# Experts layer: norm statistics between the updates of x, router products between transposes, twelve shared tiles ahead

## The diff under test

Only the experts stage is touched. Statistics of tile t - 1 and aggregation of tile t - 2 are issued behind the update of tile t, and variance and power are taken in two halves of eight tiles, each signalled by itself. The router's products of a pair of tiles are issued behind the transposes of the next pair. FIRST goes from 11 to 12.

```diff
--- before.py
+++ after.py
@@ -715,13 +715,14 @@
         block = ctx.enter_context(nc.Block())
 
         N = NT + NB
-        FIRST = 11
+        FIRST = 12
         is_tile = lambda i: i < FIRST or i >= FIRST + NB
         tile_of = lambda i: i if i < FIRST else i - NB
         block_of = lambda i: i - FIRST
         tokens = lambda i: TT if is_tile(i) else P
         gathered = wall[0:TT, 0:2 * NT * D].rearrange("p (r t d) -> p r t d", r=2, d=D)
         ROUTE = 2
+        half_of = lambda v, p: v[:, p * NT // 2:(p + 1) * NT // 2]
 
         @block.sync
         def _(sp):
@@ -771,7 +772,11 @@
             pool.tensor_copy(first[:, :], firsti[:, :]).then_inc(rank_done, 1)
             pool.tensor_copy(below[:, :], stepi[:, :]).then_inc(rank_done, 1)
             pool.memset(ones[:, :], 1.0).then_inc(rank_done, 1)
-            norm_pool(pool, n)
+            pool.memset(n["half"][:, :], -0.5).then_inc(n["half_set"], 1)
+            pool.wait_ge(n["half_set"], 1)
+            for p in range(2):
+                pool.wait_ge(n["var_done"], p + 1)
+                pool.tensor_tensor(half_of(n["rstd"], p), half_of(n["var"], p), half_of(n["half"], p), ALU.pow).then_inc(n["rstd_done"], 1)
 
             for r in range(2):
                 if r == 0:
@@ -827,7 +832,7 @@
             over_t = lambda v: v.unsqueeze(1).to_broadcast([TT, NT, E])
 
             def softmax():
-                dve.wait_ge(r_full, 1)
+                dve.wait_ge(r_full, NT // 2)
                 logits = x_bank[0:TT, 0:NT * E].rearrange("p (t e) -> p t e", e=E)
                 step(dve.tensor_reduce(mx[:, :], logits, AX.X, ALU.max))
                 dve.tensor_tensor(key[:, :, :], logits, wide(mx[:, :]), ALU.subtract).then_inc(exp_go, 1)
@@ -902,13 +907,38 @@
                 step(dve.tensor_reduce(owner[:, :], owns[:, :, :], AX.X, ALU.add))
                 dve.tensor_scalar(offset[:, :], owner[:, :], float(WE), float(-WE), ALU.mult, ALU.add).then_inc(offsets_set, 1)
 
+            def statistics(t):
+                dve.wait_ge(o_read, t + 1)
+                dve.bn_stats(out=n["stats"][:, t, :], in_=K["x"][:, t, :]).then_inc(n["stats_done"], 1)
+
+            def aggregate(t):
+                dve.wait_ge(n["stats_done"], t + 1)
+                dve.bn_aggr(out=n["mv"][:, t, :], in_=n["stats"][:, t, :]).then_inc(n["mv_done"], 1)
+
+            def variance(p):
+                dve.wait_ge(n["mv_done"], (p + 1) * NT // 2)
+                dve.tensor_scalar(half_of(n["var"], p), half_of(n["mv"][:, :, 1], p), 1e-5, None, ALU.add).then_inc(n["var_done"], 1)
+
             for t in range(NT):
                 dve.wait_ge(o_full, t + 1)
 
                 dve.scalar_tensor_tensor(out=K["x"][:, t, :], in0=d_bank[t % 4][0:TT, 0:D], scalar=K["gate_tanh"][:, 0:1],
                                          in1=K["x"][:, t, :], op0=ALU.mult, op1=ALU.add).then_inc(o_read, 1)
-            dve.wait_ge(o_read, NT)
-            norm_vector(dve, n, K["x"], xn[:, :, 0:D])
+                if t >= 1:
+                    statistics(t - 1)
+                if t >= 2:
+                    aggregate(t - 2)
+                if t == NT // 2 + 1:
+                    variance(0)
+            statistics(NT - 1)
+            aggregate(NT - 2)
+            aggregate(NT - 1)
+            variance(1)
+            for p in range(2):
+                dve.wait_ge(n["rstd_done"], p + 1)
+                for t in range(p * NT // 2, (p + 1) * NT // 2):
+                    dve.tensor_scalar(xn[:, t, 0:D], K["x"][:, t, :], n["mv"][:, t, 0:1], n["rstd"][:, t:t + 1],
+                                      ALU.subtract, ALU.mult).then_inc(n["xn_done"], 1)
 
             def x_turned(i):
                 b = block_of(i)
@@ -980,20 +1010,24 @@
                     mm = pe.matmul(d_bank[t % 4][0:TT, 0:D], K["attT"][:, i, t * TT:(t + 1) * TT], K["T_Wo"][:, i, :],
                                    start=(i == 0), stop=(i == KC - 1))
                 mm.then_inc(o_full, 1)
+            def route(g):
+                if g == 0:
+                    pe.wait_ge(wr_in, 16)
+                pe.wait_ge(t_read, g + 1)
+                for t in (2 * g, 2 * g + 1):
+                    for k in range(KC):
+                        mm = pe.matmul(x_bank[0:TT, t * E:(t + 1) * E], xnT[:, k, t * TT:(t + 1) * TT], wr[:, k, :],
+                                       start=(k == 0), stop=(k == KC - 1))
+                mm.then_inc(r_full, 1)
+
             for g in range(NT // 2):
                 pe.wait_ge(n["xn_done"], 2 * g + 2)
                 if g >= 2:
                     pe.wait_ge(t_read, g - 1)
                 transpose_tiles(pe, g_bank[g % 2], xn, g, K["ident"]).then_inc(t_full, 1)
-            pe.wait_ge(t_read, NT // 2)
-
-            def route():
-                pe.wait_ge(wr_in, 16)
-                for t in range(NT):
-                    for k in range(KC):
-                        mm = pe.matmul(x_bank[0:TT, t * E:(t + 1) * E], xnT[:, k, t * TT:(t + 1) * TT], wr[:, k, :],
-                                       start=(k == 0), stop=(k == KC - 1))
-                mm.then_inc(r_full, 1)
+                if g:
+                    route(g - 1)
+            route(NT // 2 - 1)
 
             def prefix():
 
@@ -1049,7 +1083,6 @@
                     return NR
                 return pe.value_load(offset[0:1, block_of(i):block_of(i) + 1], min_val=0, max_val=(E - 1) * WE)
 
-            route()
             pe.wait_ge(shared_in, 32)
             at = {}
             for i in range(N + 2):
```

## The computation

```python
x = x + jnp.tanh(g_xattn[0]) * _L0_xattn_ref(_layernorm(x), ctx_2048, ...)
x = x + jnp.tanh(g_ffn[0]) * _L0_ffn_ref(_layernorm(x), gate_w, w_gate_up, w_down, shared_gate_up, shared_down)
...
def _L0_ffn_ref(x, ...):             # H = 256, I = 512, E = 8, K = 2
    shared_out = (silu_and_mul(x @ shared_gate_up)) @ shared_down
    probs = softmax(x @ gate_w)      # the router
    topk_w, topk_i = lax.top_k(probs, K)
    topk_w = topk_w / sum(topk_w)
    # every token: sum over its two experts of topk_w * silu_and_mul(x @ w_gate_up[e]) @ w_down[e]
    return moe_out + shared_out
```

## Where the time went without the edit

| what | value |
|---|---|
| median of 3 runs | 3070.75 us (3070.58 to 3070.97) |
| profiled execution, its own time | 3064.5 us |
| profiled execution, span in the trace | 3062.8 us |
| TensorE (PE) busy | 2859.5 us, 93% |
| VectorE (DVE) busy | 2139.5 us, 70% |
| ScalarE (ACT) busy | 1696.9 us, 55% |
| GpSimd (POOL) busy | 1652.1 us, 54% |
| experts stage in the trace | about 746 to 1109 us |

### One profiled run, no edit

How to read it: one execution, slowest core, us unless ns; L and a number is a source line. 1 busy time by engine, 2 the same in 40 slices (tenths; PEclk the granted TensorE clock), 3 DMA queues, 4 the chain that set the end, 5 groups by cost and what they waited for, 6 DMA issues and landing times. The chain is left out here.

```text
span 3062.8 us, 59858 instructions
## 1 busy us (share of the span) xinstructions
PE 2859.5 (93%) x20910; PEld 2463.4 (80%) x20910; DVE 2139.5 (70%) x3314; ACT 1696.9 (55%) x3063; POOL 1652.1 (54%) x1795
## 2 busy tenths in 40 slices
PE   5999999998889957999999999999999999977999
PEld 3999999997546635888888888888888888866998
DVE  4888888886412263877777787777777778766554
ACT  2666666663212214667666666666666666652443
POOL 3888888885221104565555655566565565631322
PEclk8999999999889978999999999999999999997999
DMA  4554454453711121111101111011110111122000
GB/s 135 152 151 144 147 151 143 147 151 83 212 52 46 41 54 48 59 51 37 59 29 59 49 38 59 29 59 48 39 58 30 59 35 52 36 78 94 7 6 12
DMA packets 107280, 225.11 MB, mean 74 GB/s; under 512 B 32224, under 2 KB 80464, under 8 KB 102192
## 3 DMA queue, kind: packets, MB, share of 16 engines
q1 hardware_dynamic: 101888, 215.86, 23.2%
q0 software_dynamic: 3216, 8.29, 0.8%
q10 hardware_dynamic: 2112, 0.12, 0.1%
HBM read 193.24 MB, written 27.33 MB: 72 GB/s over the span
## 5 line engine op out<-in xcount | busy, mean ns | idle before, releaser
L1561 DVE TENSOR_TENSOR a_probT<-a_p,a_probT 125x448 fp32r<-125x448 f32 x768 | 459.2, 617 | 155.4 <-ACT a_probT L1494 152.3
L1494 ACT CAST a_probT<-a_p 125x448 fp32r<-125x448 f32 x768 | 396.2, 538 | 255.2 <-PE a_p L1678 250.9
L1555 DVE TENSOR_REDUCE a_mxs<-a_s 112x1 f32<-112x1500 f32 x256 | 439.8, 1718 | 96.2 <-PE a_s L1666 92.7
L1693 PE MATMUL a_o<-a_probT,a_val 125*64 125x224 f32 x3072 | 473.1, 277 | 1.7 <-DVE a_probT L1561 0.9
L1678 PE MATMUL a_p<-ident,a_prob 112*125 112x112 f32 x3072 | 438.6, 274 | 2.5 <-DVE a_probT L1561 2.3
L1678 PEld LDWEIGHTS a_p<-ident,a_prob 112*125 112x125 f32 x3072 | 387.7, 188 | 43.7 <-issue 26.7
L1487 ACT ACTIVATE a_prob<-a_s,a_mxs 112x1500 f32<-112x1500 f32 x256 | 389.8, 1523 | 15.6 <-DVE a_mxs L1555 14.5
L1693 PEld LDWEIGHTS a_o<-a_probT,a_val 125*64 125x64 f32 x3072 | 337.7, 136 | 38.0 <-issue 24.5
L442 POOL TENSOR_TENSOR l_rows_lo<-l_raw,l_rows_hi 125x512 fp32r<-125x512 f32 x192 | 273.1, 1422 | 106.0 <-ACT l_rows_hi L477 106.0
L1411 POOL TENSOR_TENSOR a_two<-a_picked 64x224 f32<-64x224 f32 x128 | 84.5, 660 | 432.9 <-DVE a_picked L1573 432.9
L445 POOL TENSOR_TENSOR l_phik_lo<-l_phif,l_phik_hi 125x512 fp32r<-125x512 f32 x192 | 297.7, 1550 | 11.9 <-ACT l_phik_hi L483 11.9
(11 more groups left out here) (304 smaller groups left out, 7349.3 us busy)
## 6 DMA issues: line engine op xcount, KB each, us to landing
l_rawT<-in_ctxT SPq DMA_DIRECT2D x32, 1500.0 KB, 6.2
a_rawT<-in_ctxT SPq DMA_DIRECT2D x32, 1500.0 KB, 6.2
l_raw<-in_ctx SPq DMA_DIRECT2D x32, 1344.0 KB
e_wall<-in_L_ffn_w_gate_up SPq DMA_DIRECT2D x8, 1024.0 KB, 14.0
W_hi<-w_out_hi SPq DMA_DIRECT2D x32, 192.0 KB, 2.4
W_lo<-w_out_lo SPq DMA_DIRECT2D x32, 192.0 KB, 2.4
l_raw<-in_ctx SPq DMA_DIRECT2D x32, 156.0 KB
e_xb<-sorted_x SPq DMA_DIRECT2D x35, 129.0 KB, 2.1
```

The costliest lines, as they stand in the source:

```text
L1494: act.copy(p_target(j, f, 0), p_source(i)).then_inc(p_hi[i], 1)
L1555: dve.tensor_reduce(mxs[:, j:j + 1], s_bank[0:TT, :, 0:GW], AX.XY, ALU.max, negate=True).then_inc(max_done, 1)
L1561: dve.tensor_tensor(p_target(j, f, 1), p_source(i), p_target(j, f, 0).bitcast(F32), ALU.subtract).then_inc(p_read[i], 1)
L1693: mm = pe.matmul(o_bank[0:2 * PW, at:at + 2 * TT], flat(val[:, ch, j, :, :]), flat(probT[j % 2][:, ch, :, :]), start=(ch == 0), stop=(ch = ...
```

## Timing with the edit

The kernel needs nearly the same time, 0.27% less.

The changed kernel took 3062.79 us in the median of 9 runs (3058.80 to 3065.89), beside 3070.78 us for the kernel before (9 runs): 8.0 us, a ratio of 0.9973 with a 95% interval of 0.9963 to 0.9983. The forecast was 3055 us, 15.5 us faster, in a range of 3047 to 3059; the time came out on the right side, with half the gain, and above the range. The changed kernel's profiled execution took 3064.87 us, its span 3063.2 us: almost the 3062.8 us of the span before, although the medians differ by 8 us. That is the first thing to explain.

What follows compares the result with a forecast made beforehand. One chain was taken to set the time, from projections, norm and router through scatter to the first sorted block; 9 (router's end) + 1.5 (clock) + 5 (twelfth tile) = 15.5 us faster, so 3055 us, range 3047 to 3059.

Steps and rivals of the forecast that it cites:

- The wait of 11.67 us in which the forecast placed the twelfth tile: TensorE before the first sorted block: the twelfth tile, 5.55 us, fits inside the wait and leaves the tail; gain about 5 us.
- Statistics between the updates: VectorE's loop of x updates: statistics move between updates, the loop stays near TensorE's pace, normalising starts 8.3 us earlier.
- Router products between the transposes: TensorE's router: products move between transposes, gaps of about 1 us go; router ends about 9 us earlier, perhaps 1.5 more.
- The rival in which the clock stays full through the router: TensorE's router: a full clock halves its 11.77 us, giving about 3048 us; no chance of its own stated.
- Softmax, ranks and scatter unchanged behind the router: Chain behind the router: softmax, ranks and scatter follow unchanged, with no gain or loss of their own.
- The tail gives back perhaps 0.5 us: End of the experts stage: gathers have one tile less to hide under, giving back perhaps 0.5 us.

## Review

### Why the prediction was half right

The main cause: while GpSimd scatters the tokens, TensorE's signals reach ScalarE and VectorE up to 14 us late, and this delays the shared-expert tiles that run ahead of the sorted blocks, so that TensorE comes to the first block later than the block's tokens, before the change as after it. The wait of 11.67 us in which the forecast placed the twelfth tile is therefore absent in six of the seven traces with the scatter, among them one of the two of the unaltered kernel before. With the scatter replaced by plain transfers from SyncE, in the tokens' own order and so without the sorting, no tile was held up and the kernel took 3044.0 us, 0.9908 (0.9894 to 0.9922) of the kernel before, where the changed kernel with its scatter took 0.9973. The changed kernel's trace accounts for that: three waits of TensorE, 15.2 us in all, and 5.4 us more for the products behind them at a granted clock below 1.00 (0.50 from 836 to 840 us) make 20.6 us, and the first block started 20.2 us sooner without the scatter.

Positions below count from the first projection of the experts stage.

- Statistics between the updates, normalising about 8.3 us sooner: right. It starts 17.8 us into the stage instead of 25.7, 8.0 us sooner, and the loop of updates keeps TensorE's pace.
- Router products between the transposes, the router's end 9 to 10.5 us sooner (of which 1.5 us, worked out from no row, for a clock that might fall later): this term was too large. It ended 10.4 us sooner in the first pair of traces, one of either kernel (34.6 against 44.9 us), but a second trace of the kernel before has 41.9, and the changed kernel's two traces have 34.6 and 37.0: 5 to 7 us sooner. From the start of normalising to the router's end it took 19.2 and 16.2 us before the change and 16.8 and 18.5 after it, so moving the products shows no gain of its own. The clock goes with this: in the second trace of the kernel before it was 1.00 from 776 to 780 us, and in the changed kernel's second trace 0.50 from 768 to 788 us. The rival in which the clock stays full through the router didn't happen; the 3048 us given for it would be 3049 by halving the router's 11.77 us.
- Softmax, ranks and scatter unchanged behind the router: right. From the router's end to the reading of the sorted tokens it took 70.1 and 69.2 us before, 68.6 and 68.0 after.
- TensorE waits 11.67 us for the first block, so that a twelfth tile of 5.55 us fits inside that wait for a gain of 5: this is the step that failed. The twelfth tile alone, put into the kernel before, gave nothing, 1.0002 (0.9994 to 1.0011). A second trace of the unaltered kernel shows no wait for the first block at all; TensorE had been held up 9.16 us by one late signal alone, and began the first block 125.9 us into the stage instead of 119.6. The one trace that the forecast rested on came from an execution without late signals.
- The gain that is left is that of norm and router: without the twelfth tile they took 0.9977 (0.9966 to 0.9987) of the kernel before, about 7 us, where the whole change in the same session had 0.9982. In that kernel's trace TensorE's first tile (36.5 against 41.7 us in the second trace of the kernel before), the last scatter's issue (103.4 against 108.4), the last late signal (107.8 against 113.0) and the first block (120.9 against 125.9) all come about 5 us sooner, so the traces don't tell whether the gain comes through the tiles' sooner start or through the scatter's sooner end.
- The tail gives back perhaps 0.5 us: right in kind, too small. Behind the first block the stage took 237.7 us with twelve tiles ahead (238.2 in the second trace) and 241.9 with eleven, 3.7 to 4.2 us less for a tile of 5.55, so the tail gave back 1.4 to 1.9 us. An addition waits 3.24 us for its gather.

So the time came out on the forecast side through the sooner norm, as far as the traces show; of the 15.5 us the tile's 5 and part of the router's were not there.

The first pair of traces hid this. Their spans are almost equal, 3062.8 and 3063.2 us: the stage was 3.8 us shorter after the change (360.8 against 364.6), not 8, as the trace before had no late signals and the one after had, and it began 3.07 us later, behind stages that the change doesn't touch. The sign was in the table of times: the profiled execution before took 3064.5 us, 6.25 us under the median of 3070.75. About half of that, 3.2 us, is the stage's sooner end against the second trace; the rest lies outside the stage.

What delays the signals stays open, and so does why one trace of seven with the same scatter had none. Starting beside the loads of the experts' weights isn't needed for it: with those loads issued ahead of the blank rows, the last of them 37 us before the scatter, TensorE was held up again (6.15 us before one product), and in the second trace of the kernel before the weights were in when the scatter began. Whether that overlap adds to it isn't settled: with the loads moved the time was 0.9972 (0.9961 to 0.9983), 4.8 us under the changed kernel's median of the same session, with overlapping intervals. The number of bytes moved isn't it, as the plain transfers move as many (225.11 MB in the whole kernel). The plain transfers differ from the scatter in the engine that issues them, in their addresses and in their length (25 us of issue instead of 42), and these weren't tried apart. The Trainium skill, in "DMA: Bandwidth & Descriptors", section "SWDGE vs HWDGE vs iDMA", says that GpSimd's software writes the descriptors of transfers issued from GpSimd and hardware those of SyncE's; the queue rows agree, with 3216 packets in the software queue before the change and 1680 with the scatter's transfers moved to SyncE. That this difference is the cause is not shown.

### What to carry to other kernels

Before a wait in a trace is spent as slack, compare the profiled execution's own time with the median: if it lies under it by as much as one term of the forecast, here 6.25 us beside 5, take a second trace. Where two chains meet at one point, ask of both how far they can slip, and count the gain on one only down to the other; here a tile moved ahead of such a point was worth nothing (1.0002), as the engine that computes it was the one that came last. A wait that ends on a signal for which no instruction has just ended, on several engines at once, points at late signals and not at the work on either side.

### What the runs showed of the hardware

During a run of 32 indirect scatters issued by GpSimd, 1.25 us apart in each of two rounds of 16, TensorE's signals came late in six traces of seven, by up to 14 us. In four of the six the last two came within 0.1 us of each other, 4.3 to 4.7 us after the last scatter's issue (at 854.06 on VectorE and 854.12 on ScalarE in the changed kernel's trace, whose last scatter was issued at 849.55); with the weights loaded first VectorE's last one came 2.1 us before the last scatter. The 35 later scatters of the results, one to a block and some 5.8 us apart, showed none in any trace. With the plain transfers in place of the 32 scatters the experts stage was 20 us shorter, 340.6 instead of 360.8 us.

TensorE's waits cost in the clock behind them, too. Behind the wait of 11.67 us in the first trace of the kernel before, the granted clock was 0.50 (1.2 GHz) from 866 to 870 us and the first block's gate and up products took 6.92 us; in the second trace, without that wait, they took 3.86 us at 1.00 (2.4 GHz).
